# Unit 0's near rows and replicated layer-0 result written by PE, 32 first gathers in place of 46, another order of the first layer-1 loads

### What does this kernel compute?

```python
e = jnp.stack([tbl_0[ids[:, 0]], ..., tbl_38[ids[:, 38]]], axis=1)      # (1024, 39, 16)
z0 = einsum('bid,bjd->bdij', e, e).reshape(B, D, 39 * 39)
cur0 = relu(einsum('bdk,kl->bld', z0, W0))                              # 128 channels
next_h, direct0 = split(cur0, 2, axis=1)                                # 64 each
z1 = einsum('bid,bjd->bdij', e, next_h).reshape(B, D, 39 * 64)
cur1 = relu(einsum('bdk,kl->bld', z1, W1))
z = sum(concatenate([direct0, cur1], axis=1), axis=-1)
h = relu(concatenate([z, dense_ctx], axis=1) @ W_top1 + b_top1)
y = relu(h @ W_top2 + b_top2) @ W_top3
```

### What was edited?

For unit 0, `own` and `hop` alone are loaded, into parts of `hid_rep[0]` (its four tiles are used otherwise until unit 2); four matmuls with 0/1 matrices (`near_pick`) write the near rows to PSUM, and four more (`hid_pick`) write unit 0's replicated layer-0 result to the factor buffers, in place of the store, the load and the copies. The near rows lie in one PSUM tensor of four slots (`wide`), of which `zs` and `cur1` are parts. Unit 0's feature rows are loaded right behind. Layer 0 of units 1 and 2 moves into unit 0's layer 1; that of units 3 to 5 stands inside layer 1 of units 1 to 3, at the tile that `LATE_NEAR` gives. GpSimd issues 32 gathers ahead of its first low part and 20 instead of 12 within unit 0. In units 1 to 3 the order of SyncE's loads and of ScalarE's copies is another: the hidden rows of a unit are asked for one step earlier in the order. Fewer dummy matmuls are left.

```diff
-FIRST_GATHERS, POOL_GATHERS = 46, (2, 3, 3, 4)
+FIRST_GATHERS, UNIT0_GATHERS, POOL_GATHERS = 32, (3, 5, 3, 9), (2, 3, 3, 4)
+LATE_NEAR = {1: 1, 2: 0, 3: 0}
...
-FACTORS = [("own", 0, 0), ("hop", 0, 0), ("own", 1, 0), ("hop", 1, 0)]
-for _u in range(UNITS):
-    _own, _hop = ([("own", _u + 2, 0)], [("hop", _u + 2, 0)]) if _u + 2 < UNITS else ([], [])
+FACTORS = [("hid", 0, 0), ("hid", 0, 1), ("own", 1, 0), ("hop", 1, 0), ("hid", 0, 2), ("hid", 0, 3), ("own", 2, 0), ("hop", 2, 0)]
+for _u in range(1, UNITS):
     _hid = [("hid", _u, t) for t in range(TJ)]
-    FACTORS += _hid[:2] + _own + _hop + _hid[2:] if _u == 0 else _own + _hid[:1] + _hop + _hid[1:]
+    if _u + 2 < UNITS:
+        _n = LATE_NEAR.get(_u, -1) + 1
+        FACTORS += _hid[:_n] + [("own", _u + 2, 0)] + _hid[_n:_n + 1] + [("hop", _u + 2, 0)] + _hid[_n + 1:]
+    else:
+        FACTORS += _hid
 FACTOR_AT = {f: k for k, f in enumerate(FACTORS)}
-
-
-def tower(nc, table, ids, id_base, w0_ij, w0_ji, w1_split, w1_plain, dense_t, w_top1, b_top1, w_top2, b_top2,
+MOVED = [f for f in FACTORS if f[:2] != ("hid", 0)]
+MOVED_AT = {f: k for k, f in enumerate(MOVED)}
...
+        near_pick = hid_rep[0][0:PAIR0, 0, 0:NEAR * PAIR0].rearrange("p (n l) -> p n l", l=PAIR0)
+        hid_pick = hid_rep[0][HALF:P, 2, :].rearrange("p (t l) -> p t l", l=P)
+        hop_first = hid_rep[0][0:PAIR0, 1, :]
+        own_first = hid_rep[0][0:PAIR0, 3, :]
         w0_back = z0[:, :, 0:WIDE]
         w1_whole = feat_rep[1][:].rearrange("p s u -> p (s u)")[:, 0:NSPLIT * WIDE].rearrange("p (n l) -> p n l", l=WIDE)
 
         cur0 = ps("cur0", [P, U])
-        cur1 = ps("cur1", [P, U])
         factor = [ps(f"factor{k}", [P, U]) for k in range(2)]
-        zs = ps("zs", [P, DMAX, U])
+        wide = ps("wide", [P, NEAR, U])
+        zs = wide[:, 0:DMAX, :]
+        cur1 = wide[:, NEAR - 1, :]
...
-                    for _ in range(POOL_GATHERS[t]):
+                    for _ in range(POOL_GATHERS[t] if u else UNIT0_GATHERS[t]):
...
+            sp.dma_start(near_pick, sel_near).then_inc(picks_in, 16)
+            sp.dma_start(hid_pick, sel_hid).then_inc(picks_in, 16)
...
+            def load_first():
+                sp.wait_ge(x_stored[0], stored(0))
+                sp.dma_start(own_first, bass.AP(x_dram.tensor, 0, [[U, FIELDS], [0, CYC], [1, U]])).then_inc(own_first_in, 16)
+                sp.dma_start(hop_first, bass.AP(x_dram.tensor, HOP * U, [[U, FIELDS], [U, CYC], [1, U]])).then_inc(hop_first_in, 16)
...
+                if u == 2:
+                    sp.wait_ge(z0_made, far_made(0))
+                    sp.wait_ge(near_spread, NEAR)
+                    sp.wait_ge(hid_spread, TJ)
+                elif u > 2:
+                    sp.wait_ge(factor_moved, MOVED_AT["hid", u - 2, TJ - 1] + 1)
+                sp.wait_ge(h_stored[u % 2], h_at(u))
...
-            load_pair(0)
+            load_first()
+            load_feat(0)
             store_x(1)
-            sp.wait_ge(near_in, 16)
-            sp.wait_ge(hop_in, 16)
-            load_feat(0)
             load_pair(1)
             store_x(2)
+            load_pair(2)
+            load_feat(1)
+            load_hidden(1)
             store_x(3)
-            load_pair(2)
-            load_hidden(1)
-            load_feat(1)
-            for u in range(UNITS):
-                if 0 < u and u + 3 < UNITS:
+            load_pair(3)
+            load_feat(2)
+            store_hidden(2)
+            load_hidden(2)
+            for u in range(1, max(LATE_NEAR) + 1):
+                store_x(u + 3)
+                load_pair(u + 3)
+                store_hidden(u + 2)
+                load_hidden(u + 2)
+                load_feat(u + 2)
+            load_tower()
+            for u in range(max(LATE_NEAR) + 1, UNITS):
+                if u + 3 < UNITS:
                     store_x(u + 3)
-                if 0 < u < UNITS - 1:
+                if max(LATE_NEAR) + 2 < u + 1 < UNITS:
                     load_feat(u + 1)
                     load_hidden(u + 1)
                 if u + 3 < UNITS:
                     load_pair(u + 3)
                 if u + 2 < UNITS:
                     store_hidden(u + 2)
-                if u == 1:
-                    load_tower()
...
+            def unit_first():
+                relu0(0)
+                round_hi(0, 0)
+                round_phi(0, 0)
+                round_hi(0, 1)
+                move("own", 1, 0)
+                round_phi(0, 1)
+                move("hop", 1, 0)
+                round_hi(0, 2)
+                round_phi(0, 2)
+                relu0(1)
+                store_hidden(1)
+                move("own", 2, 0)
+                round_hi(0, 3)
+                round_phi(0, 3)
+                move("hop", 2, 0)
+                move("hid", 1, 0)
...
+            def make_z0_first():
+                dve.wait_ge(w0_folded, 1)
+                dve.wait_ge(own_first_in, 16)
+                dve.wait_ge(near_spread, 2)
+                times(z0[:, 0:2, :], wide[0:PAIR0, 0:2, :], own_first, 2).then_inc(z0_made, 1)
+                dve.wait_ge(near_spread, NEAR)
+                times(z0[:, 2:NEAR, :], wide[0:PAIR0, 2:NEAR, :], own_first, NEAR - 2).then_inc(z0_made, 1)
+                dve.wait_ge(hop_first_in, 16)
+                times(z0[:, NEAR:, :], wide[0:PAIR0, 0:FAR, :], hop_first, FAR).then_inc(z0_made, 1)
...
+            def unit_first():
+                make_z0_first()
+                sum0(0)
+                dve.wait_ge(feat_in[0], 16)
+                make_products(0, 0)
+                make_lo(0, 0)
+                make_products(0, 1)
+                make_lo(0, 1)
+                make_z0_near(1)
+                make_z0_far(1)
+                make_products(0, 2)
+                make_lo(0, 2)
+                make_products(0, 3)
+                make_z0_near(2)
+                make_lo(0, 3)
+                make_z0_far(2)
+                sum0(1)
+
+            def unit_late(u):
+                dve.wait_ge(feat_in[u % 2], 16 * (u // 2 + 1))
+                for t in range(TJ):
+                    make_products(u, t)
+                    make_lo(u, t)
+                    if t == LATE_NEAR[u]:
+                        make_z0_near(u + 2)
+                    elif t == LATE_NEAR[u] + 1:
+                        make_z0_far(u + 2)
+                        sum1(u - 1)
+                    if t == 2 and u < 3:
+                        sum0(u + 1)
+                if LATE_NEAR[u] == 0:
+                    sum0(u + 2)
...
+            def keep_warm(n):
+                for _ in range(n):
+                    nc.tensor.matmul(mlp_ps[:].rearrange("p m n -> p (m n)"), w0_sb[:, 0, :], w0_sb[:, 0:U // WIDE, :], start=True, stop=True)
+
+            def spread_near():
+                pe.wait_ge(picks_in, 32)
+                pe.wait_ge(own_first_in, 16)
+                for t in range(NEAR):
+                    nc.tensor.matmul(wide[0:PAIR0, t, :], near_pick[:, t, :], own_first, start=True, stop=True).then_inc(near_spread, 1)
+
+            def spread_hid(t):
+                if t < 2:
+                    pe.wait_ge(act0_done, 1)
+                elif t == 2:
+                    pe.wait_ge(z0_made, near_made(1))
+                else:
+                    pe.wait_ge(z0_made, far_made(1))
+                nc.tensor.matmul(factor[FACTOR_AT["hid", 0, t] % 2][:], hid_pick[:, t, :], act0[0][HALF:, :], start=True, stop=True).then_inc(hid_spread, 1)
...
+                        keep_warm(3)
+                        spread_hid(2)
+                        layer0(1)
+                        pool_lo(0, 0)
+                    elif u == 0 and t == 3:
                         layer0(2)
+                    elif u in LATE_NEAR and t == LATE_NEAR[u] + 1:
+                        layer0(u + 2)
...
-            pe.wait_ge(x_stored[0], stored(0))
+            pe.wait_ge(w1_parted, 1)
             keep_warm(8)
+            spread_near()
             layer0(0)
-            keep_warm(10)
-            layer0(1)
-            keep_warm(5)
-            pe.wait_ge(w1_parted, 1)
+            keep_warm(1)
+            spread_hid(0)
+            spread_hid(1)
+            keep_warm(2)
...
+def picks():
+    row = np.arange(PAIR0)
+    i, c = row // CYC, row % CYC
+    near = np.zeros((PAIR0, NEAR, PAIR0), np.float32)
+    for t in range(NEAR):
+        near[(i + NEAR * c + t) % FIELDS * CYC + c, t, row] = 1
+    p = np.arange(P)
+    hid = np.zeros((HALF, TJ, P), np.float32)
+    for t in range(TJ):
+        hid[p // GI * TJ + t, t, p] = 1
+    return near, hid
```

More of the change, by code:

```diff
@@ L129, in tower @@
         w0_in = sem("w0_in")
+        picks_in = sem("picks_in")
+        own_first_in = sem("own_first_in")
+        hop_first_in = sem("hop_first_in")
+        near_spread = sem("near_spread")
+        hid_spread = sem("hid_spread")
         w1_in = sem("w1_in")
@@ L167, in stored, with h_at, near_made, far_made @@
             return 16 * (1 + len(WRAPS)) * (u // EB + 1)
+        def h_at(u):
```

(151 more changed lines are left out.)

25 lines of the change are left out of this document (11 added, 14 removed).

### What does the profiler show before the change?

How to read it: one execution, slowest core, us unless ns; L and a number is a source line. 1 busy time by engine, 2 the same in 40 slices (tenths; PEclk the granted TensorE clock), 3 DMA queues, 4 the chain that set the end, 5 groups by cost and what they waited for, 6 DMA issues and landing times.

```text
span 769.6 us, 8009 instructions
## 1 busy us (share of the span) xinstructions
PE 728.1 (95%) x2574; PEld 461.8 (60%) x2574; DVE 690.8 (90%) x515; ACT 408.2 (53%) x570; POOL 575.8 (75%) x452
## 2 busy tenths in 40 slices
PE   0796899999999999999999999999999999999987
PEld 0343466556666666666666666666666666666755
DVE  2227899999999999999999999999999999999894
ACT  1013454656555656656555556556556566565563
POOL 6776688888878887888878887888878878543342
PEclk9999999999999999999999999999999999999999
DMA  5578898888878777898778777888878787875500
GB/s 127 125 184 185 189 221 203 221 203 215 188 162 198 194 186 177 191 215 210 175 170 193 192 190 173 208 214 192 177 173 195 187 189 182 214 204 124 129 2 0
DMA packets 101838, 136.21 MB, mean 177 GB/s; under 512 B 73147, under 2 KB 79726, under 8 KB 89732
## 3 DMA queue, kind: packets, MB, share of 16 engines
q1 hardware_dynamic: 91252, 131.75, 71.0%
q0 software_dynamic: 10240, 2.64, 3.8%
q10 hardware_dynamic: 304, 1.31, 0.7%
HBM read 127.46 MB, written 8.20 MB: 176 GB/s over the span
## 4 chain that ended last, share of the span: by engine, by line
PE 72%; DVE 8%; POOL 6%; DMA 6%; issue 5%; ACT 2%; SPq 0%; DVEq 0%; ACTq 0%
PE cur L554 12%; PE cur L555 12%; PE cur L525 11%; PE cur L545 11%; PE cur L528 8%; PE cur L561 7%; PE cur L535 6%; POOL emb L184 6%; DMA near<-x_dram 5%; DVE zr L468 3%; DVE zs L463 2%; DVE z_lo L476 2%; PE mlp_ps L582 2%; PE mlp_ps L590 1%; POOL z_plo L193 1%
## 5 line engine op out<-in xcount | busy, mean ns | idle before, releaser
L184 POOL DMA_INDIRECT emb<-table,ids_sb x320 | 304.6, 952 | 84.4 <-issue 69.4
L193 POOL TENSOR_TENSOR z_plo<-zr,z_hi 128x1024 fp32r<-128x1024 f32 (+1 forms) x128 | 271.0, 2117 | 98.8 <-ACT z_hi L328 67.0
L323 ACT ACTIVATE z_hi<-zs 128x1024 fp32r<-128x1024 f32 (+1 forms) x128 | 145.2, 1135 | 255.5 <-DVE zs L463 255.5
L554 PE MATMUL cur<-z_hi,w_hi 128*128 128x512 f32 x512 | 254.0, 496 | 0.0
L468 DVE TENSOR_TENSOR zr<-feat_rep,factor 128x1536 f32<-128x1536 f32 (+1 forms) x128 | 206.1, 1610 | 0.0
L555 PE MATMUL cur<-z_hi,w_lo 128*128 128x512 f32 x512 | 202.5, 396 | 0.0
L463 DVE TENSOR_TENSOR zs<-feat_rep,factor 128x1024 f32<-128x1024 f32 (+1 forms) x128 | 173.2, 1353 | 8.0 <-ACT factor L348 4.4
L476 DVE TENSOR_TENSOR z_lo<-zs,z_hi 128x1024 fp32r<-128x1024 f32 (+1 forms) x128 | 172.3, 1346 | 7.7 <-PE cur L561 6.5
L545 PE MATMUL cur<-zr,w_sb 128*128 128x512 f32 x256 | 131.7, 595 | 4.6 <-DVE zr L468 4.5
L328 ACT ACTIVATE z_hi<-zr 128x1024 fp32r<-128x1024 f32 (+1 forms) x128 | 121.3, 948 | 23.6 <-DVE zr L468 19.2
L525 PE MATMUL cur<-z,w_sb 117*128 117x512 f32 x256 | 119.3, 610 | 7.5 <-DVE z L449 7.5
(11 more groups left out here) (51 smaller groups left out, 355.1 us busy)
## 6 DMA issues: line engine op xcount, KB each, us to landing
feat_rep<-x_dram SPq DMA_DIRECT2D x32, 1280.0 KB, 8.7
hid_rep<-h_dram SPq DMA_DIRECT2D x31, 1024.0 KB, 12.8
near<-x_dram SPq DMA_DIRECT2D x32, 936.0 KB
own<-x_dram SPq DMA_DIRECT2D x32, 234.0 KB
hop<-x_dram SPq DMA_DIRECT2D x32, 234.0 KB
emb<-table,ids_sb POOLq DMA_INDIRECT x320
h_dram<-act SPq DMA_DIRECT2D x30, 128.0 KB, 4.4
x_dram<-emb SPq DMA_DIRECT2D x32, 80.0 KB
```

Source lines behind the costliest of these rows:

```text
L184: nc.gpsimd.indirect_dma_start(emb[q][:, g, :], None, table, bass.IndirectOffsetOnAxis(ids_sb[:, k:k + 1], 0)).then_inc(gathered[q], 16)
L193: nc.gpsimd.tensor_tensor(z_plo[k % PLO_BUFS][:, 0:POOL_LO[t], :], zr[n % ZR_BUFS][:, 0:POOL_LO[t], :], z_hi[n % HI_BUFS][:, DVE_LO[t]:SPL ...
L323: nc.scalar.activation(z_hi[n % HI_BUFS][:, 0:DVE_LO[t], :], zs[:, 0:DVE_LO[t], :], ACT.Copy).then_inc(hi_made, 1)
L554: nc.tensor.matmul(cur1[:], w1_hi[:, S_AT[t] + s, :], z_hi[n % HI_BUFS][:, s, :], start=False, stop=False)
```

### How long did it take before?

| | |
|---|---|
| median of 3 runs | 769.69 us (768.24 to 775.6) |
| the profiled execution's own time / span | 771.41 / 769.6 us |
| granted PE clock, mean | 0.996 |
| busy: PE / VectorE / ScalarE / GpSimd | 728.1 / 690.8 / 408.2 / 575.8 us |
| PE's longest wait, for the store of unit 0's rows | 21.7 us |
| VectorE's waits for near rows up to 90 us, 4 of them | 32.8 us in total |
| VectorE busy in 0 to 103 us / in 400 to 423 us | 49.4 us / 22.9 us |

### What was predicted before the run?

Waits for rows were taken to bound the kernel ahead of unit 1, then VectorE at about 21.5 us a unit. About 22 us won, less 2 to 5 for GpSimd, leaving 19 to 20: 750 us, range 743 to 759.

### What happened to the run time?

The kernel now needs 2.6% more time.

The changed kernel takes 792.42 us (median of 4 runs, 788.86 to 794.52), the kernel before 768.97 beside it: a ratio of 1.0264, 95% interval 1.023 to 1.0299. It is slower. (The ratio takes in all four runs of each kernel, and one of the kernel before took 775.6; the two medians alone give 1.030.)

The account below looks back on a forecast made before the run.

Parts of the forecast that it names:

- Nothing is bounded by arithmetic: Where the change acts, ahead of unit 1: VectorE waits for unit 0's near rows until 31.35 us, then for unit 1's.
- the first layer-1 product 23 us sooner: Unit 0's start: relu0 at about 34, feature load asked for at about 24 taking 8.7; first product at 34 to 36.
- Unit 1's products 22 us sooner: Unit 1's start: 20 gathers at 1.25 us apiece, feature and hidden rows at 66 to 68, products about 22 us sooner.
- What is won ahead of unit 1 reaches the end, unless another engine takes over.: From unit 2's work on: VectorE nearly always busy, about 21.5 us a unit, PE close to as full, so the lead stays.
- GpSimd, at 23.5 us a unit, takes 2 to 5 us back.: While GpSimd gathers 12 a unit it needs 23.5 us against VectorE's 21.5, taking 2 to 5 off the 22.
- The strongest way to the other side: Units 1 to 3: loads collide with gathers, near loads 4 to 8 us late, PE stalls: 772 us; within 1% had 0.07.

### Why was the prediction wrong?

It forecast 750 us and a gain of 20; the kernel took 792.42, 2.6% more than before (ratio 1.0264, 1.023 to 1.0299).

The main cause is the order in which SyncE issues its DMAs for units 1 to 5. The change puts the store of the gathered rows of units 4 to 7 behind the hidden and feature loads (2,304 KB), and the hidden load directly behind the hidden store that it waits for. A turn of the queue then takes 25.75 us, where VectorE needs 21.5, and VectorE stands in front of near rows in five units running (3 to 7), 25.2 us in all between 80 and 220 us (4.0 in the kernel before). With nothing but the stores of units 4 to 7 moved back ahead of the hidden loads the changed kernel took 770.64 us, a ratio of 1.000 (0.9979 to 1.0021) to the kernel before, and these waits were 5.1 us. The other way round, the kernel before with these stores put behind the loads took 782.31 (1.0153). With the stores ahead of the loads, but SyncE kept waiting for the hidden store first, it was 775.92: roughly three quarters of the cost (16.5 of 21.8 us) are the place behind the loads, a quarter is SyncE's wait. With layer 0 of units 3 to 5 put back ahead of layer 1 and the queue left as it is, the one run taken gave 791.24, so that move is not the cost; GpSimd's 14 fewer first gathers stand in the kernel at 770.64 as well, so they aren't either.

That explains half of the error. From 750 to 792.4 are 42.4 us: 21.8 are the queue's order, and the other 20.6 are the gain that did not come even with the order put right.

The steps of the prediction, one by one:

- *"Nothing is bounded by arithmetic" ahead of unit 1, and the first layer-1 product 23 us sooner, at 34 to 36.* Nearly right: it came at 38.72 for 58.07, 19.4 sooner. The gathered rows were stored 1.9 us later (the issue at 19.71 for 17.80), the rest is the spreads and ScalarE.
- *Unit 1's products 22 us sooner, its feature and hidden rows there at 66 to 68.* This step failed by more than half: 80.22 for 90.04, 9.8 us. It worked from the gathers on and had no term for the trip of the hidden rows through DRAM: relu of unit 1 comes only at 60.4, since its layer 0 now stands inside unit 0; the store took 11.2 us and the load behind it 7.4. And the start of unit 0's layer 1 is a bad milestone: in the kernel before VectorE had unit 1's 4 us of layer-0 products done by then, in the changed one not yet. By VectorE's busy time the lead was 12.1 us at 60 us (27.09 for 14.98) and 4.3 at 80 us (33.78 for 29.50): most of it was gone before the queue's order for units 4 to 7 could act.
- *"What is won ahead of unit 1 reaches the end, unless another engine takes over."* This is the step that turned the sign. It took the 21.5 us a unit from the trace of before and asked only engines whether they could keep up. The queue was not costed, though the diff reorders it for five units. The runs showed a turn of 25.75 us in its place, worth 21.8 us of time. The sign of it was in the trace of before: the same wrapped stores (the three small ones behind each row store) take 1.67 us to issue at 58.79 and 6.01 at 106.54, behind other transfers.
- *GpSimd, at 23.5 us a unit, takes 2 to 5 us back.* PE stood idle 0.1 us in front of the matmuls on GpSimd's low products in the whole run (1.6 before). The price was not there to be seen, as the near rows held everything; this step stays undecided.
- *The strongest way to the other side: near loads late by 4 to 8 us each, 772 us.* The waits came out as 5.2, 1.5, 3.1, 7.9 and 7.6 us, so late near loads were named; their cause was not a collision with gathers (the DMA engines were less busy, 0.73 for 0.86 of the time) but the order. At 772 us it lies within 1% of the kernel before, which was given 0.07; the outcome that came, slower by over 1%, was given 0.02, without the queue having been read.

On the row store behind the loads: the Trainium skill, "DMA: Bandwidth & Descriptors", section "Queues, rings and completion order", says that on each DMA engine the descriptors of a queue are consumed in ring order. The traces are in line with that, and they show where the time goes: from the row store to the load that needs it were 14.3 us behind 2,304 KB (120.25 to 134.59) and 8.8 with the loads behind the store (106.12 to 114.93 in the kernel before), and 2.4 us of either lie behind the end of the store's issue. So the difference is in the issue, 11.9 for 6.4 us, in which SyncE itself stands; why the issue takes so long is not shown.

PE's granted clock was lower as well (0.90 in 80 to 220 us, 1.00 before). In 80 to 103 us its mean was 0.73, part of the stretch at 1.2 GHz and part at 2.4, behind a wait of PE for VectorE of 7.8 us that ended at 83.16. That part does not come from the row stores: with them moved back it was 0.75. From 103 to 220 us it was 0.94, and 1.00 with the stores moved back, so this part goes with the idleness that the late near rows cause.

What stays open: why the lead that is left at 80 us is worth so little at the end. With unit 3's rows stored ahead of the first hidden load, besides the stores of units 4 to 7 moved back, VectorE had 4.8 us more done than in the kernel before at 80 us, and unit 2 started 7.7 us sooner (103.82 for 111.53), yet the kernel took 769.36 us (0.9982, 0.9965 to 1.0). Part of the lead goes in two waits of VectorE, 3.25 us at 133.65 behind PE's layer 1 and 1.47 us at 174.73 for near rows. Two things beside them were not tried. The change also moves the eight loads for the perceptron's weights and inputs: they are issued from 154.89 to 161.53 us there (101.18 to 105.50 in the kernel before), and the own and near loads whose rows VectorE waits for at 174.73 follow at 161.63 and 162.55. And GpSimd, with 12 gathers a unit, has no gap over 0.31 us from 143 to 180 us; from 36 to 200 us SyncE waits 41.0 us for gathers ahead of its row stores (23.2 in the kernel before), so GpSimd may be the next limit.

### What carries over to other kernels?

When a diff reorders one DMA queue, write its turn down as a chain (issue, what it waits for, what lies ahead of it in bytes) and compare the turn with the time that the busiest engine needs a unit: here 25.75 against 21.5 us. Put a small store that a later load waits for ahead of the large loads, and do not put a load directly behind the store that it needs. Measure a lead by the busy time that the bounding engine has behind it at a fixed moment, not by when one landmark instruction starts.

### What did the runs show of the hardware?

- Issuing is not free of what is in flight. The same three small row stores (issues of one form) took 1.66 us on SyncE with little ahead of them, and 5.1 to 14.7 us right behind 1.0 to 2.3 MB of loads. SyncE's next issue starts only when they are done.
- Another issuing engine is no way around it. Unit 1's 128 KB hidden store, issued by ScalarE, took 7.1, 9.3, 11.2 and 12.4 us from its issue to the load that stood waiting for it with SyncE's feature load in flight (four kernels with one and the same order up to there), and 3.5 us in the one where the feature load was not yet issued.
- Three kernels whose queues have one order up to 80 us had unit 1's first product at 80.22, 78.57 and 76.66 us: the early DMA phase scatters by some microseconds, and a single profile does not resolve a gain of that size there.
